# Second layer of a two-layer graph network: three gathered places per row, all other edges in one stream of 47 chunks

**Profiler page.** The page is one execution under the profiler, slowest core; times in us unless marked ns, Lnnn a source line. Parts: engine busy times, 40 slices in busy tenths (PEclk is TensorE's granted clock), DMA queues, the critical chain, the costliest instruction groups (busy, mean ns, idle before and its releaser), DMA issues.

```text
span 655.1 us, 8466 instructions
## 1 busy us (share of the span) xinstructions
PE 425.2 (65%) x2258; PEld 335.9 (51%) x2258; DVE 412.5 (63%) x1922; ACT 239.0 (36%) x436; POOL 370.3 (57%) x393
## 2 busy tenths in 40 slices
PE   2348876788888988878876861465555455544551
PEld 1236665577776777767766750243333334333331
DVE  3954545889999899999996851344433444433441
ACT  0795344655556566766652240011111111111111
POOL 0003333356667577767776207777777777777750
PEclk9668787789899999999998995567575667667677
DMA  8998545679999999999644313344444444444431
GB/s 259 420 378 331 178 176 176 224 259 351 347 348 332 313 328 335 354 361 360 236 128 115 114 65 91 107 122 122 121 126 121 121 122 120 125 123 121 123 102 35
DMA packets 41430, 135.74 MB, mean 207 GB/s; under 512 B 7714, under 2 KB 24996, under 8 KB 37284
## 3 DMA queue, kind: packets, MB, share of 16 engines
q1 hardware_dynamic: 18772, 80.62, 32.1%
q0 software_dynamic: 18432, 50.36, 29.0%
q10 hardware_dynamic: 4176, 4.19, 1.9%
HBM read 122.55 MB, written 12.58 MB: 206 GB/s over the span
## 4 chain that ended last, share of the span: by engine, by line
DVE 29%; POOL 28%; PE 23%; issue 13%; ACT 4%; DMA 1%; POOLq 0%; ACTq 0%; DVEq 0%
POOL HJ L273 28%; PE z L873 7%; DVE DG L451 4%; DVE prod L421 4%; PE o L818 3%; PE code L828 3%; PE o L883 3%; PE by_row L818 3%; DVE C L332 2%; DVE st L309 1%; DVE W L336 1%; DVE W L328 1%; DVE prod L428 1%; ACT junk L680 1%; PE by_row L859 1%
## 5 line engine op out<-in xcount | busy, mean ns | idle before, releaser
L273 POOL DMA_INDIRECT HJ<-h_rows,NBR x384 | 368.9, 961 | 256.2 <-DVE NBR L408 119.2
L654 DVE TENSOR_REDUCE prod<-HJ 128x256 f32<-128x1280 f32 x32 | 75.2, 2349 | 146.1 <-DMA HJ<-h_rows,NBR 146.1
L680 ACT ACTIVATE junk<-A 128x2048 bf16<-128x2048 f32 x64 | 121.8, 1903 | 1.0
L873 PEld LDWEIGHTS z<-DG,HJ 128*128 128x128 f32 x768 | 93.1, 196 | 1.8
L873 PE MATMUL z<-DG,HJ 128*128 128x128 f32 x768 | 93.1, 279 | 0.0
L828 PE MATMUL code<-A,POW 128*128 128x256 bf16 x512 | 71.4, 296 | 0.0
L421 DVE CUSTOM_DVE_ANT_0 prod<-G,HJ 128x256 f32<-128x256 f32 x160 | 66.3, 417 | 0.0
L935 PE MATMUL g_rows<-HJ,RT 128*128 128x256 f32 x32 | 18.3, 672 | 64.1 <-DMA HJ<-h_rows,NBR 64.1
L828 PEld LDWEIGHTS code<-A,POW 128*128 128x128 bf16 x512 | 50.1, 103 | 15.8 <-issue 0.9
L935 PE MATMUL lists<-HJ,RT 128*128 128x256 f32 x32 | 18.0, 662 | 60.0 <-DMA HJ<-h_rows,NBR 60.0
L935 PEld LDWEIGHTS g_rows<-HJ,RT 128*128 128x128 f32 x32 | 7.4, 288 | 74.7 <-DMA HJ<-h_rows,NBR 74.7
(11 more groups left out here) (147 smaller groups left out, 797.7 us busy)
## 6 DMA issues: line engine op xcount, KB each, us to landing
A<-in_adj_dram SPq DMA_DIRECT2D x32, 2048.0 KB, 11.3
HJ<-h_rows,NBR POOLq DMA_INDIRECT x384, 3.3
X<-in_x_dram SPq DMA_DIRECT2D x4, 1024.0 KB, 11.8
h_rows<-G SPq DMA_DIRECT2D x4, 1024.0 KB, 9.9
out_dram<-junk SPq DMA_DIRECT2D x32, 128.0 KB, 2.3
h_rows<-G ACTq DMA_DIRECT2D x3, 1024.0 KB, 5.0
h_rows<-G ACTq DMA_DIRECT2D x1, 768.0 KB, 3.7
EW<-in_L_gnn_edge_w_dram SPq DMA_DIRECT2D x1, 256.0 KB, 2.7
```

Of the source, the lines that this page charges most:

```text
L273: g.indirect_dma_start(out=HJ[:, t % SLOTS, c, :], out_offset=None, in_=table, in_offset=bass.IndirectOffsetOnAxis(ap=NBR[:, t, c:c + 1], ...
L654: ysum.by(V.tensor_reduce(YD[:, t % 2, :], HJ[:, t % SLOTS, 0:KD, :].rearrange("p k d -> p d k"), AX.X, ALU.add))
L680: checked.by(S_.activation(junk[:], A[:, t % ABUF, j * (N // 2):(j + 1) * (N // 2)], ACT.Square, accum_out=SQ[:, t, j:j + 1]))
L873: mm = MM(bZ[:, d * P:(d + 1) * P], HJ[:, t % SLOTS, c, d * P:(d + 1) * P], DG[:, t % 2, c, :], start=c == 0, stop=c == CH - 1)
```

**Starting point.**

- time, median of 3: 663.65 us (663.15 to 664.73)
- profiled execution, its own time: 656.91 us
- its span: 655.1 us
- busy of the span: TensorE, VectorE, ScalarE, GpSimd: 65%, 63%, 36%, 57%
- chain that ended last, largest parts by engine: VectorE 29%, GpSimd 28%, TensorE 23%, issue 13%
- largest line of that chain: the gathers, L273, 28%
- the 384 gathers: 368.9 us busy, 961 ns each, 3.3 us from issue to landing
- sum of the five direct places, L654: 32 of 2349 ns

**Task.**

```python
def _L1_gnn_ref(H_in, A, W):
    A_ = A + jnp.eye(A.shape[0], dtype=A.dtype)
    d_inv_sqrt = jax.lax.rsqrt(A_.sum(axis=1))
    A_norm = A_ * d_inv_sqrt[:, None] * d_inv_sqrt[None, :]
    return jax.nn.relu(jnp.matmul(jnp.matmul(A_norm, H_in), W))

h = jnp.maximum(_layernorm(x, axis=-1), 0.0)
x = x + _L0_gnn_ref(h, adj, ...)      # attention over the edges of a row
h = jnp.maximum(_layernorm(x, axis=-1), 0.0)
x = x + _L1_gnn_ref(h, adj, L1_gnn_W)
```

**Patch.** In the second layer a row has three direct places (`K2 = 3`); every further edge, of whichever tile, goes into one stream in row order. Tile `t` may use the stream from position 184 t up to at most 184 (t + 1) + 128, and the stream is cut into 47 chunks of 128 edges, each gathered once. A tile's edges lie in the 3 or 4 chunks of its window (`LOW2` to `HIGH2`, 108 pairs of tile and chunk in all), and TensorE sums those with one 128 x 128 matrix per pair. That makes 3 x 32 + 47 = 143 gathers in the second layer, where there were 192. The places in the stream are computed once, when the first layer has seven iterations left without new tiles; the lists of four tiles are made there, and those of tile t + 4 in the second layer's iteration t. The list of a chunk can be gathered when every tile whose window reaches it is listed. The lists of the first layer keep their form, with the columns of `LST` in another order and one more place for them in all tiles. Three more constants are made at the start, by GpSimd, and 32 one-column memsets on VectorE.

```diff
...
+K2 = 3
+L2 = L - K2
+LC = L2 + 1 + L
+STEP2 = 184
+SLACK2 = 128
+LOW2 = [STEP2 * t // P for t in range(T)]
+HIGH2 = [(STEP2 * (t + 1) + SLACK2 - 1) // P for t in range(T)]
+NC2 = HIGH2[-1] + 1
+W2 = max(h - l + 1 for l, h in zip(LOW2, HIGH2))
+AHEAD = 4
+assert AHEAD <= 5
+DRING = 6
+CRING = 18
...
-LB = 16
+LB = 8
...
             g.wait_ge(stored1, 16 * len(GROUPS))
+            zt_ps.wait(g, T - 1)
             for t in range(T):
-                if t < SLOTS:
-                    zt_ps.wait(g, T - SLOTS + t)
-                else:
-                    y_ps.wait(g, t - SLOTS)
-                    ysum.wait(g, t - SLOTS)
-                gather(t, table1, g1)
-            g.wait_ge(end_d, 5)
+                if t >= DRING:
+                    ysum.wait(g, t - DRING)
+                for k in range(K2):
+                    g.indirect_dma_start(out=HJF[:, t % DRING * K2 + k, :], out_offset=None, in_=table1,
+                                         in_offset=bass.IndirectOffsetOnAxis(ap=NBR[:, t, k:k + 1], axis=0)).then_inc(gd[t % DRING], 16)
+                for c in range(HIGH2[t - 1] + 1 if t else 0, HIGH2[t] + 1):
+                    acc2.wait(g, max(u for u in range(T) if LOW2[u] <= c))
+                    if c >= CRING:
+                        y_ps.wait(g, max(u for u in range(T) if LOW2[u] <= c - CRING))
+                    g.indirect_dma_start(out=HJF[:, DRING * K2 + c % CRING, :], out_offset=None, in_=table1,
+                                         in_offset=bass.IndirectOffsetOnAxis(ap=NBR2[:, c:c + 1], axis=0)).then_inc(gc[c % CRING], 16)
+            g.wait_ge(end_d, 7)
...
+            for t in range(T):
+                ins = V.memset(low2[:, t:t + 1], float(LOW2[t] * P))
+            ins.then_inc(c_low, 1)
...
+            def stream():
+
+                step = lambda k: p_dve.wait(v, 0, k)
+                code.wait(v, T - 1)
+                checked.wait(v, T - 1)
+                p_dve.by(V.memset(MK, 1.0))
+                p_dve.by(V.memset(SX[:, 0:1], 0.0))
+                p_dve.by(V.memset(JS2, 0.0))
+                p_dve.by(V.memset(ROW2, 0.0))
+                step(1)
+                p_dve.by(V.memset(MK[:, :, 0], 0.0))
+                p_dve.by(V.tensor_copy(VAL2, VAL[:, :, K2:]))
+                step(6)
+                p_dve.by(V.tensor_tensor_scan(CUM2.rearrange("p t k -> p (t k)"), MK.rearrange("p t k -> p (t k)"),
+                                              VAL2.rearrange("p t k -> p (t k)"), 0.0, ALU.mult, ALU.add))
+                step(7)
+                p_dve.by(V.tensor_scalar(HALF2, CUM2[:, :, L2 - 1], 0.5, -0.5, ALU.mult, ALU.add))
+
+            def stream_b():
+                step = lambda k: p_dve.wait(v, 0, k)
+                v.wait_ge(p_ps, 1)
+                p_dve.by(V.tensor_tensor_scan(SX[:, 1:], TOT2, mark2[:], 0.0, ALU.add, ALU.max))
+                step(9)
+                p_dve.by(V.tensor_tensor(RS2, PFX2, SX[:, 0:T], ALU.add))
+                step(10)
+                p_dve.by(V.tensor_tensor(PLC2, CUM2, RS2.unsqueeze(2).broadcast_to([P, T, L2]), ALU.add))
+                p_dve.by(V.scalar_tensor_tensor(BASE2, RS2, -1.0, HALF2, ALU.mult, ALU.subtract))
+                listed.wait(v, T - 1)
+                step(11)
+                p_dve.by(V.tensor_tensor(LST[:, :, 0:L2], PLC2, VAL2, ALU.mult))
+                step(12)
+                v.wait_ge(c_low, 1)
+                negc2.by(V.tensor_tensor(NEGC2, BASE2, low2[:], ALU.add))
+
+            def rows2(t):
+                n = (HIGH2[t] - LOW2[t] + 1) * P
+                dist2.wait(v, t)
+                if t >= 2:
+                    listed2.wait(v, t - 2)
+                rmat2.by(V.tensor_scalar(R2[:, t % 2, 0:n], DIST2[:, t % 2, 0:n], HALF2[:, t:t + 1], None, ALU.is_le))
+
+            def lists2(t):
+                l, n = LOW2[t], HIGH2[t] - LOW2[t] + 1
+                pl = PL2[t % 2][:, 0:n, :]
+                listed2.wait(v, t)
+                ml2.by(V.tensor_tensor(MAT2[:, 0:n, :], pl[:, :, 0:L2], eabs[:, l:l + n].unsqueeze(2).broadcast_to([P, n, L2]), ALU.is_equal))
+                row2.by(V.tensor_tensor(ROW2[:, l:l + n], pl[:, :, L2], ROW2[:, l:l + n], ALU.add))
+                ml2.wait(v, t)
+                tl2.by(V.tensor_tensor(TL2[:, 0:n, :], pl[:, :, L2 + 1 + K2:], MAT2[:, 0:n, :], ALU.mult))
+                tl2.wait(v, t)
+                sj2.by(V.reduce_sum(js2[:, 0:n], TL2[:, 0:n, :], AX.X))
+                sj2.wait(v, t)
+                aj2.by(V.tensor_tensor(JS2[:, l:l + n], JS2[:, l:l + n], js2[:, 0:n], ALU.add))
+                aj2.wait(v, t)
+                acc2.by(V.tensor_scalar(NBR2[:, l:l + n], JS2[:, l:l + n], float(N), float(N), ALU.add, ALU.min))
+
+            def edges2(t):
+                l, n = LOW2[t], HIGH2[t] - LOW2[t] + 1
+                row2.wait(v, t)
+                rowl2.by(V.tensor_scalar(ROWL[:, 0:n], ROW2[:, l:l + n], -float(t * P), None, ALU.add))
+                rowl2.wait(v, t)
+                if t >= 2:
+                    y_ps.wait(v, t - 2)
+                rt2.by(V.tensor_tensor(RT2S[:, t % 2, 0:n * P].rearrange("p (c n) -> p c n", c=n), col1[:].unsqueeze(1).broadcast_to([P, n, P]),
+                                       ROWL[:, 0:n].unsqueeze(2).broadcast_to([P, n, P]), ALU.is_equal))
...
+                if i == T:
+                    stream()
+                if i == T + 1:
+                    stream_b()
+                if 0 <= i - T - 2 < AHEAD:
+                    rows2(i - T - 2)
+                    lists2(i - T - 2)
...
-            zt_ps.wait(v, T - 1)
+            edges2(0)
             for t in range(T + 3):
+                if t + AHEAD < T:
+                    rows2(t + AHEAD)
                 if t < T:
-                    if t >= RING:
-                        y_ps.wait(v, t - RING)
-                    edge_matrix(t, rt1)
-                    v.wait_ge(g1[t % SLOTS], 16 * CH * (t // SLOTS + 1))
-                    if t >= 2:
-                        yd.wait(v, t - 2)
-                    ysum.by(V.tensor_reduce(YD[:, t % 2, :], HJ[:, t % SLOTS, 0:KD, :].rearrange("p k d -> p d k"), AX.X, ALU.add))
+                    v.wait_ge(gd[t % DRING], 16 * K2 * (t // DRING + 1))
+                    sum2a.by(V.tensor_tensor(YA[:, t % 2, :], HJF[:, t % DRING * K2, :], HJF[:, t % DRING * K2 + 1, :], ALU.add))
                 if 0 <= t - 3 < T:
                     n = t - 3
                     o1_sb.wait(v, n)
                     if n >= 2:
                         v.wait_ge(stored[n % 2], 16 * (n // 2))
                     o_add.by(V.tensor_tensor(OT[:, n % 2, :], Y2[:, n % 2, :], X[:, n, :], ALU.add))
+                if t < T:
+                    sum2a.wait(v, t)
+                    ysum.by(V.tensor_tensor(YD[:, t % 2, :], YA[:, t % 2, :], HJF[:, t % DRING * K2 + 2, :], ALU.add))
+                if t + AHEAD < T:
+                    lists2(t + AHEAD)
+                if t + 1 < T:
+                    edges2(t + 1)
...
+            def distance2(t):
+                n = (HIGH2[t] - LOW2[t] + 1) * P
+                if t == 0:
+                    negc2.wait(a, 0)
+                if t >= 2:
+                    rmat2.wait(a, t - 2)
+                dist2.by(S_.activation(DIST2[:, t % 2, 0:n], epos[:, 0:n], ACT.Abs, bias=NEGC2[:, t:t + 1]))
...
+                if 0 <= i - T - 1 < AHEAD + 1:
+                    distance2(i - T - 1)
...
+                if t + AHEAD + 1 < T:
+                    distance2(t + AHEAD + 1)
...
+            def to_edges2(t):
+                rmat2.wait(pe, t)
+                if t == 0:
+                    p_dve.wait(pe, 0, 10)
+                if t >= 2:
+                    sj2.wait(pe, t - 2)
+                    row2.wait(pe, t - 2)
+                for k in range(HIGH2[t] - LOW2[t] + 1):
+                    mm = MM(PL2[t % 2][:, k, :], R2[:, t % 2, k * P:(k + 1) * P], LST[:, t, :], start=True, stop=True)
+                listed2.by(mm)
...
+                if i == T:
+                    p_dve.wait(pe, 0, 7)
+                    MM(TOT2, ones[:], CUM2[:, :, L2 - 1], start=True, stop=True)
+                    MM(PFX2, below[:], CUM2[:, :, L2 - 1], start=True, stop=True).then_inc(p_ps, 1)
+                if 0 <= i - T - 2 < AHEAD:
+                    to_edges2(i - T - 2)
...
             def gathered_sum(t):
-                s = t % SLOTS
                 if t >= 2:
                     yd.wait(pe, t - 2)
                 MM(bY[t % 2][:, 0:D], ident[:], G[:, t, 0:D], start=True, stop=False)
-                pe.wait_ge(g1[s], 16 * CH * (t // SLOTS + 1))
-                rt1.wait(pe, t)
-                y_ps.by(MM(bY[t % 2][:, 0:D], RT[:, t % RING, :], HJ[:, s, KD, :], start=False, stop=True))
+                rt2.wait(pe, t)
+                for c in range(LOW2[t], HIGH2[t] + 1):
+                    pe.wait_ge(gc[c % CRING], 16 * (c // CRING + 1))
+                    k = c - LOW2[t]
```

(4 more changed lines are left out.)

**Estimate beforehand.** The prediction took the second layer to be bound by GpSimd's issue of gathers, one per 1.25 us. It summed 663.65 - 61 + 9 + 5 + 1 = 617 us, 8 times in 10 between 605 and 636.

**Effect.** The edit saved 4.6% of the run time.

| | before | after |
|---|---|---|
| time, median of 10 | 663.31 us (661.33 to 665.54) | 638.88 us (627.85 to 644.31) |
| ratio after / before | | 0.9537, 95% interval 0.9497 to 0.9577 |
| span of the profiled execution | 655.1 us | 637.0 us |
| last gather of layer 1, first of layer 2, last of layer 2 | 365.4, 393.7, 633.1 us | 368.2, 412.5, 616.5 us |

The changed kernel's executions spread over 627.85 to 644.31 us, and the ratio is taken from the four of them that lie within 1.5% of the quickest, so it is lower than the quotient of the medians. By it the change is worth 30.7 us of 663.3, by the medians 24.4 us. The kernel is faster either way. Its time is 632.9 us by the ratio (0.9537 x 663.65), inside the range of 605 to 636 us, while the median of all ten lies 3 us above it; the gain forecast was 47 us.

The account below looks back on a forecast made before the run.

Parts of the forecast that it names:

- The removed term, 61 us: Second layer: 49 of 192 gathers go, each 1.25 us of GpSimd's issue, 61 us in all, all on the path.
- The rising clock: TensorE in the second layer: its clock, 0.66 at 53% busy, was expected to rise with the fuller engine.
- 5.5 us for the mix: Second layer: TensorE's time per tile was expected to end near 5.5 us as its clock rises.
- 5.9 us per tile, 9 us given back: Second layer: engines close to each other and lists needed two tiles on make 5.9 us per tile, giving back 9 us.
- the 4.2 us that the prediction had: VectorE's work per tile in the second layer, with the added list operations and the smaller sums: about 4.2 us.
- I add 5 us: Before the second layer's first gather: placing and four tiles' lists between VectorE's norms, partly hidden by TensorE's products, add 5 us.
- The 1 us for constants at the start: Start of the kernel: making the constants adds 1 us.
- The strongest way to the other side, 685 us: Second layer: TensorE at low clock, waiting in turn with VectorE, 8 us per tile, 685 us; slower overall got 0.04.

**Why the prediction was right in its direction and too high in its gain.**

The main cause of the measured outcome: the second layer had been paced by GpSimd's issue of gathers, one per 1.25 us, and 49 of 192 went. With 48 of them left out of the kernel before, and nothing added, the ratio to it was 0.9025, or 64.7 us. The changed kernel gained 30.7 us by its ratio (0.9537), against a forecast of 47 us. The other 34 us were given back. One part, 16 us, came back when ScalarE made each list's distances an iteration earlier and nothing else changed: they had closed a circle of waits through three engines, and in 17 of 24 turns of it TensorE had a mean granted clock of 0.75 to 0.78. Another 16 us came back when the placing and the making of the lists were left out altogether (599.31 us, ratio 0.9056), some 13 us of them between the layers by the profiled executions. The last 2 us, from there to the kernel before with 144 gathers (598.45 us), are less than the two intervals allow to tell. These shares are differences of ratios times 663.3 us; the spans of single profiled executions give 21 us for the circle and 20 us for the lists.

- **The removed term, 61 us, was right.** From first to last gather the kernel before took 239.4 us for 192 gathers, and with 144 of them 179.2 us, 1.25 us each. One gather is 0.95 us busy, and it is the spacing that counts. The Trainium skill, "Perfetto Trace Analysis", section "GPSIMD Engine Instruction", asks for just that: time GpSimd's instructions by the spacing of their starts. This trace agrees, 1.25 us against 0.95.
- **The rising clock was right in its direction.** In a stretch of 150 us of the second layer TensorE's mean granted clock went from 0.64 to 0.81. But that mean hides two kinds of turn. In 17 of 24 turns in a row it was 0.75 to 0.78, with TensorE busy 5.4 to 6.1 us, and in seven it was 1.00, with TensorE busy 3.8 to 4.2 us. The prediction had 5.5 us for the mix and an estimate of 4.5 us at full clock.
- **The step that failed: "5.9 us per tile, 9 us given back".** It took the busy times of the engines, 5.5 us for TensorE and 5.6 us for the gathers, and added 0.3 us because they are close and because lists are made two tiles before their gathers. Measured were 204.0 us from first to last gather, 6.4 us per tile, so some 25 us given back there in the profiled execution. VectorE's work was even less than the 4.2 us that the prediction had: 3.6 us per turn. No engine was full: TensorE was busy 77%, VectorE 53%, GpSimd 69%. What paced the tile was a circle: product with W1 on TensorE, its scaling on ScalarE, then the next list's distances because they stood behind it in ScalarE's order, the compare on VectorE, the list product and the sums on TensorE. TensorE waited 1.5 to 1.7 us for the compare in each turn. The turns at full clock took 5.4 to 5.9 us even so, near the 5.6 us that the gathers need, and the others 7.0 to 7.8 us. With the distances issued one iteration earlier and no other edit, the waits shrank, the clock stayed at 1.00 through 23 turns in a row, the kernel took 616.64 us (ratio 0.9294), and the gathers 181.9 us from first to last, their own rate again. That the order of ScalarE's work was the cause is shown; how much of the 16 us came from the waits themselves and how much from the clock is not. With two of the three direct gathers per tile left out, 64 in all, the waits for the compare stayed, 35.2 us of 150 against 35.5, and the ratio was 0.9502, not to be told from 0.9537.
- **The hand-over, "I add 5 us", was too small.** GpSimd's idle time between the layers went from 27.4 to 43.3 us. Without the placing and the lists it was 30.3 us, as it also was in the kernel before with 144 gathers. That kernel does the same work there as the kernel before, with its 27.4 us, so single executions differ by 3 us, and 13 to 16 us belong to placing and lists. The prediction let TensorE's products of 2.84 us hide part of VectorE's additions, and took the placing at about 4 us; it took VectorE 5.0 us. What it missed is that each of the four lists waits for a product queued on TensorE behind those of the first layer, and that the norms of the last tiles stand in VectorE's order behind each list. The last norm took 4.5 us on VectorE from its statistics to its end, with a list in its middle, and 2.5 us in the kernel before. To the kernel with the earlier distances a second move was added, these four lists behind the last norm: the idle time fell from 43.4 to 37.5 us and the time from 616.64 to 609.86 us, 5 us by the ratios. How the last 7 us divide between the placing of the stream and the slower products behind it stays open; two of these products took 3.3 us more than at full clock.
- **The 1 us for constants at the start cannot be told.** The last gather of the first layer began at 365.4 and 367.9 us in two kernels with the old first layer, and at 364.8 to 369.9 us in the five with the new one.
- **The strongest way to the other side, 685 us, came in part.** It had TensorE at the low clock and waiting in turn with VectorE, 8 us per tile. Such turns there were: 17 of 24 turns took 7.0 to 7.8 us, with the wait and a mean granted clock of 0.75 to 0.78. The other seven kept the clock at 1.00, so the gathers' stage came to 6.4 us per tile. The forecast had the pace from the engines' busy times; that another mechanism left the time inside the range is in part luck.

**What to carry to other kernels.**

When work is added to an in-order pipeline of several engines, do not only sum each engine's work per tile. Follow one turn through the program order of every engine, and look for an early step that stands behind another engine's last one: if it was added for a later tile, issue it an iteration sooner. Read the turns one by one, with the granted clock of each: here a mean of 6.8 us was made of turns of 5.4 to 5.9 and of 7.0 to 7.8 us. And what is built ahead "on idle engines" belongs behind the work that the next stage waits for; idle time in an engine's row is not idle time of its order.

**What the runs showed of the hardware.**

TensorE's clock did not follow its busy share. In the same stretch of 150 us it was busy 77% at a granted 0.81 in the changed kernel and 78% at 0.98 with the distances earlier; in the first its longest wait for the compare was 1.7 us, in the second 0.9 us. So in this pair of kernels the shorter waits came with a higher clock. Within the changed kernel the clock changed from turn to turn, with the same wait of 1.5 to 1.7 us ahead of each. Four turns in a row (busy time of PE, PEld, DVE, ACT, POOL, granted clock, DMA share, GB/s):

```profile
454.71:460.20 5.49, 3.97 (x22) 3.25 (x22) 3.59 (x14) 1.35 (x3) 4.27 (x5) 1.00 0.49 130
460.20:467.77 7.57, 5.87 (x23) 4.55 (x23) 3.52 (x14) 1.46 (x3) 5.74 (x7) 0.77 0.44 125
467.77:474.93 7.16, 5.64 (x22) 4.54 (x22) 3.55 (x14) 1.35 (x3) 5.33 (x7) 0.76 0.39 116
474.93:480.38 5.45, 3.75 (x21) 3.04 (x21) 3.59 (x14) 1.46 (x3) 4.23 (x5) 1.00 0.43 120
```

The two turns at 1.00 are as short as the gathers allow, and the two others 1.7 to 2.1 us longer. A wait of this length was not followed by a lower clock each time.

Between the layers the product z of a tile, 24 instructions, took 2.84 us at a granted clock of 1.00. Others took mostly 4.1 to 4.7 us; one of 4.55 us had a mean of 0.62. In the changed kernel the one behind the placing of the stream was slow. The product for that placing (L1089) had waited for VectorE, and TensorE was idle for 2.0 us just before:

```profile
375.15 0.42 PE L1089 MATMUL code<-A,ones 128*128 128x32 f32 x2 [2.03 <-DVE A L626]
...
375.62 4.55 PE L1033 MATMUL z<-DG,HJ 128*128 128x128 f32 x24
...
382.86 2.84 PE L1033 MATMUL z<-DG,HJ 128*128 128x128 f32 x24
```

For the same tile it took 4.55 us in each of the four profiled kernels that place the stream, and 2.84 us in each of the three that do not. The slower one costs 1.7 us there. That it comes from the idle time ahead of it fits these seven, but was not tried by itself, and one tile earlier z took 4.6 to 4.7 us in six of the seven traces, with or without a placing.
